# A three-layer graph network on one core: the first two dense phases take their units in pairs

### What is the reference?

```python
h = jnp.maximum(_layernorm(x), 0.0)
x = x + _L0_gnn_ref(h, edge_attr_64, edge_index, ...)   # 2 layers of exphormer_layer
h = jnp.maximum(_layernorm(x), 0.0)
x = x + _L1_gnn_ref(h, edge_index, ...)                 # 1 layer

def exphormer_layer(h, edge_attr, src, dst, p):
    ...                                                  # edge attention -> wV, Z
    h_attn = (wV / (Z + 1e-06)).reshape(n, D)
    h1 = layer_norm(h + (h_attn @ wo + bo), g1, be1)
    ffn = jax.nn.relu(h1 @ w1 + b1) @ w2 + b2
    return layer_norm(h1 + ffn, g2, be2)
```

### What was edited?

In the first two dense phases a pair of units (2,048 nodes, 16 per partition) is loaded, stored and, in the first phase, normalised at once. Its nodes are dealt so that the two centring products of 128x128 become four of 64x64, one for each quarter of the array; the outputs land in the two `psC` banks. Transposes go through one PSUM bank (`psT[1]`), the variance of both units through the other (`psT[0]`), and the orders of all engines are written anew for pairs. `put_steps` changes in all three dense phases, in the third from 7 + 5.6 u to 6 + 4.5 u units; nothing else of the third dense phase changes.

```diff
@@ -26,6 +26,8 @@
 ROWS = 128 * GP
 UNITS = -(-N // ROWS)
 TAIL = (N - (UNITS - 1) * ROWS) // GP
+PAIRS = UNITS // 2
+PAIR_TAIL = (N - (PAIRS - 1) * 2 * ROWS) // (2 * GP)
...
+PAIRED = [("dense", 0), ("dense", 1)]
+AHEAD = 4
...
+def groups(phase):
+
+
+    return PAIRS if phase in PAIRED else units(phase)
...
+def half(pair, k):
+
+
+    return Unit(2 * pair.n + k)
...
-        LG1 = sb("LG1", [128, 512])
+        LG1 = sb("LG1", [128, 2, 512])
         R1 = sb("R1", [128, 2, 512])
         NT = sb("NT", [128, 2, 512])
         HID = sb("HID", [128, 2, 512])
         ZT = sb("ZT", [128, 2, 4, 128])
...
         gain_row = sb("gain_row", [128, D])
         shift_row = sb("shift_row", [128, D])
-        OUT = sb("OUT", [128, 2, GP, D])
-        X2 = sb("X2", [128, 2, GP, D])
+        OUT = sb("OUT", [128, 2, 2 * GP, D])
+        X2 = sb("X2", [128, 2, 2 * GP, D])
         EA = sb("EA", [128, 2, GP, D])
         EAT = sb("EAT", [128, 2, 4, 128])
...
+        def width(ph):
+
+            return 2 * GP if ph in PAIRED else GP
+
+        def mine(buf, ph, u):
+
+            if ph in PAIRED:
+                return buf[:, u.turn % 2, :, :].rearrange("p (g a) d -> p a g d", a=2)[:, u.slot, :, :]
+            return buf[:, u.slot, 0:GP, :]
...
+            def pair_rows(t, pair):
+
+                m = PAIR_TAIL if pair == PAIRS - 1 else 128
+                return t[bass.ds(pair * 2 * ROWS, m * 2 * GP), :].rearrange("(p g) d -> p g d", g=2 * GP)
+
+            def group_rows(t, ph, u):
+
+                return pair_rows(t, u.n) if ph in PAIRED else node_rows(t, u.n, part(ph, u))
...
@@ -408,7 +445,9 @@
                 p, h = part(ph, u), u.slot
 
                 w(sp, x_centred.before(ph, u))
-                if ph[0] == "dense":
+                if ph in PAIRED:
...
+                h = u.slot
+
+                if ph in PAIRED:
+                    w(sp, rows_turned.before(ph, half(u, 1), 4))
+                    sp.dma_start(N0[part(ph, u), h, :, :], pair_rows(normed1, u.n)).then_inc(rows_loaded.sems[h], 16)
...
             def store_rows(ph, u):
                 p, h = part(ph, u), u.slot
-                w(sp, last(ph).done(ph, u))
-                sp.dma_start(node_rows(result[ph[1]], u.n, p), leaving(ph)[p, h, :, :]).then_inc(rows_stored.sems[h], 16)
+                w(sp, last(ph).done(ph, half(u, 1) if ph in PAIRED else u))
+                sp.dma_start(group_rows(result[ph[1]], ph, u), leaving(ph)[p, h, 0:width(ph), :]).then_inc(rows_stored.sems[h], 16)
...
             def put_steps(l):
 
-                first, each = (5, 3.4) if l < 2 else (7, 5.6)
+                first, each = (2, 1.9) if l < 2 else (6, 4.5)
                 return [first + int(each * u) for u in range(EUNITS)]
 
             def update(ph):
                 end = -1 if ph in FFN else 0
+
+                def pairs_(at):
+                    for m in at(5):
+                        (load_x if ph in RAW else load_n)(ph, m)
+                    for m in at(0):
+                        store_rows(ph, m)
+                    if ph in BACK:
+                        for m in at(1):
+                            load_r(ph, m)
 
...
             def square1(ph, u):
-                w(act, centred_ready.done(ph, u))
+                w(act, centred_ready.done(ph, Unit(u.n // 2) if ph in PAIRED else u))
                 act.activation(SQ1[:, u.slot, :], psC[u.slot], ACT.Square, bias=shift1(ph)).then_inc(centred_squared.sem, 1)
 
             def rstd1(ph, u):
 
                 w(act, variance_ready.done(ph, u))
-                act.activation(LG1[:, :], psT[u.slot], ACT.Ln, bias=eps_col).then_inc(variance_logged.sem, 1)
+                act.activation(LG1[:, u.slot, :], psT[0 if ph in PAIRED else u.slot], ACT.Ln, bias=eps_col).then_inc(variance_logged.sem, 1)
                 w(act, variance_logged.done(ph, u))
-                act.activation(R1[:, u.slot, :], LG1[:, :], ACT.Exp, scale=-0.5).then_inc(rstd_ready.sem, 1)
+                act.activation(R1[:, u.slot, :], LG1[:, u.slot, :], ACT.Exp, scale=-0.5).then_inc(rstd_ready.sem, 1)
...
+                def pairs_(at):
+                    for m in at(0):
+                        hidden(ph, half(m, 1))
+                    for m in at(1):
+                        square1(ph, half(m, 0))
+                        square1(ph, half(m, 1))
+                    for m in at(0):
+                        square2(ph, half(m, 0))
+                    for m in at(1):
+                        rstd1(ph, half(m, 0))
+                    for m in at(0):
+                        rstd(ph, half(m, 0), st2, GP, out_squares_summed, out_variance_logged, out_rstd_ready)
+                    if ph in RAW:
+                        for m in at(3):
+                            rstd(ph, m, st0, 2 * GP, x_squares_summed, x_variance_logged, x_rstd_ready)
+                    for m in at(0):
+                        turned_out(ph, half(m, 1))
+                    for m in at(1):
+                        rstd1(ph, half(m, 1))
+                        hidden(ph, half(m, 0))
+                    for m in at(0):
+                        square2(ph, half(m, 1))
+                    if ph in RAW:
+                        for m in at(4):
+                            square0(ph, m)
+                    for m in at(0):
+                        rstd(ph, half(m, 1), st2, GP, out_squares_summed, out_variance_logged, out_rstd_ready)
+                    for m in at(1):
+                        turned_out(ph, half(m, 0))
 
...
-            def front_a(ph, u):
+            def centre_x(ph, u):
 
                 g, h = wide[ph], u.slot
-                sum_x(ph, u)
                 w(dve, x_summed.done(ph, u))
                 dve.scalar_tensor_tensor(out=XM[:, h, 0:g, :], in0=st0[:, h, 0, 0:g].unsqueeze(2).to_broadcast([128, g, D]),
...
+                w(dve, rows_turned.before(ph, half(u, 1), 4) if ph in PAIRED else rows_turned.before(ph, u))
                 dve.scalar_tensor_tensor(out=N0[:, h, 0:g, :], in0=XM[:, h, 0:g, :], scalar=0.0,
                                          in1=st0[:, h, 3, 0:g].unsqueeze(2).to_broadcast([128, g, D]),
...
+            def pair_turned(ph, m, s):
+                w(dve, rows_turned.done(ph, half(m, s)))
+                dve.tensor_copy(HT[:, m.slot, s, :, :].rearrange("p j n -> p (j n)"), psT[1]).then_inc(turned_rows_kept.sem, 1)
...
-                if ph[0] == "dense":
+                if ph in PAIRED:
+                    w(dve, rows_stored.before(ph, Unit(u.n // 2)))
...
+                dve.tensor_tensor(out=mine(N2, ph, u), in0=rows8(psN),
                                   in1=st2[:, h, 3, :].unsqueeze(2).to_broadcast([128, GP, D]), op=ALU.mult
...
-                w(dve, residual_loaded.done(ph, u))
+                w(dve, residual_loaded.done(ph, Unit(u.n // 2) if ph in PAIRED else u))
                 if ph in P1:
                     w(dve, out_normed.done(ph, u))
-                    dve.tensor_tensor(out=NG[:, :, :], in0=N2[:, h, :, :],
+                    dve.tensor_tensor(out=NG[:, :, :], in0=mine(N2, ph, u),
                                       in1=gain_row[:, :].unsqueeze(1).to_broadcast([128, GP, D]), op=ALU.mult
                                           ).then_inc(gain_applied.sem, 1)
-                    dve.tensor_tensor(out=XS[:, :, :], in0=X2[:, h, :, :],
+                    dve.tensor_tensor(out=XS[:, :, :], in0=mine(X2, ph, u),
                                       in1=shift_row[:, :].unsqueeze(1).to_broadcast([128, GP, D]), op=ALU.add
                                           ).then_inc(residual_shifted.sem, 1)
                     w(dve, residual_shifted.done(ph, u))
                     free_out(ph, u)
-                    ins = dve.tensor_tensor(out=OUT[:, h, :, :], in0=NG[:, :, :], in1=XS[:, :, :], op=ALU.add)
+                    ins = dve.tensor_tensor(out=mine(OUT, ph, u), in0=NG[:, :, :], in1=XS[:, :, :], op=ALU.add)
                 else:
                     w(dve, out_turned.done(ph, u))
                     free_out(ph, u)
-                    ins = dve.tensor_tensor(out=OUT[:, h, :, :], in0=rows8(psN), in1=X2[:, h, :, :], op=ALU.add)
+                    ins = dve.tensor_tensor(out=mine(OUT, ph, u), in0=rows8(psN), in1=mine(X2, ph, u), op=ALU.add)
...
+                def pairs_(at):
+                    if ph in RAW:
+                        for m in at(3):
+                            squares0(ph, m)
+                    for m in at(2):
+                        pair_turned(ph, m, 0)
+                    for m in at(0):
+                        squares2(ph, half(m, 0))
+                    if ph in RAW:
+                        for m in at(4):
+                            sum_x(ph, m)
+                    for m in at(1):
+                        norm1(ph, half(m, 0))
+                    for m in at(0):
+                        norm2(ph, half(m, 0))
+                        if ph in P1:
+                            residual(ph, half(m, 0))
```

(166 more changed lines are left out.)

### Where does the old version spend its time?

One profiled execution on the slowest core, in us unless ns is written; L12 is line 12 of the kernel. 1 busy time (PEld: TensorE's weight loads), 2 busy tenths in 40 slices (PEclk: granted clock), 3 DMA queues, 4 the chain that ended last, 5 costly groups with the idle time before them and its releaser, 6 DMA issues.

```text
span 3241.1 us, 34298 instructions
## 1 busy us (share of the span) xinstructions
PE 2530.7 (78%) x9768; PEld 1159.6 (36%) x9768; DVE 2332.6 (72%) x4033; ACT 2006.2 (62%) x3995; POOL 2023.8 (62%) x2069
## 2 busy tenths in 40 slices
PE   5999999968788759999998988772777770396563
PEld 2333333346433223333333753331333330263321
DVE  6888888779866427777776778763999990497552
ACT  3888888855454437887786545442888880373331
POOL 6777774045277767777760005776777567794776
PEclk9999999989898869999998989885999995698786
DMA  2444444255322125666663543221777773463321
GB/s 71 139 137 137 136 137 123 84 160 172 123 80 69 46 80 184 188 181 184 188 184 125 181 142 112 91 77 60 227 226 227 225 215 89 117 199 121 98 94 43
DMA packets 249717, 443.45 MB, mean 137 GB/s; under 512 B 53221, under 2 KB 59711, under 8 KB 249529
## 3 DMA queue, kind: packets, MB, share of 16 engines
q1 hardware_dynamic: 191512, 384.36, 35.8%
q0 software_dynamic: 58016, 56.92, 8.8%
HBM read 274.00 MB, written 169.78 MB: 137 GB/s over the span
## 4 chain that ended last, share of the span: by engine, by line
PE 44%; DVE 18%; issue 17%; POOL 16%; DMA 2%; ACT 1%; SPq 1%; POOLq 1%; DVEq 0%; ACTq 0%
PE banks L1301 7%; PE banks L1309 7%; PE banks L1315 7%; PE banks L1324 6%; PE banks L1320 5%; PE banks L1277 5%; POOL x L631 5%; POOL out_dram L631 4%; POOL normed L631 4%; DVE st L994 3%; POOL GB L620 3%; PE banks L1332 3%; DVE st L1009 2%; DVE N L1018 2%; DVE NT L1037 2%
## 5 line engine op out<-in xcount | busy, mean ns | idle before, releaser
L1277 PE MATMUL banks<-ident,N 128*128 128x128 f32 x2076 | 319.9, 284 | 330.7 <-POOL N L651 144.5
L620 POOL DMA_INDIRECT GB<-x,gidx x400 | 381.4, 953 | 169.5 <-issue 118.5
L620 POOL DMA_INDIRECT GB<-normed,gidx x400 | 402.5, 1006 | 131.0 <-issue 121.8
L1277 PEld LDWEIGHTS banks<-ident,N 128*128 128x128 f32 x2076 | 244.3, 144 | 635.4 <-issue 376.3
L620 POOL DMA_INDIRECT GB<-in_x_dram,gidx x400 | 388.1, 970 | 132.3 <-issue 132.3
L712 ACT ACTIVATE SQ<-banks,vec 128x512 f32<-128x512 f32 x369 | 251.9, 683 | 332.3 <-PE banks L1304 215.2
L1309 PE MATMUL banks<-SQ,mean 128*128 128x512 f32 x738 | 423.8, 657 | 10.7 <-ACT SQ L712 10.7
L1301 PE MATMUL banks<-HT,center 128*128 128x512 f32 x492 | 293.8, 681 | 140.8 <-DVE HT L1026 134.2
L1058 DVE TENSOR_TENSOR N<-banks,st 128x512 f32<-128x512 f32 x246 | 169.7, 690 | 275.0 <-ACT st L708 203.4
L724 ACT ACTIVATE HID<-banks,vec 128x512 f32<-128x512 f32 x492 | 309.4, 679 | 56.4 <-PE banks L1315 56.4
L994 DVE TENSOR_REDUCE st<-X 128x8 f32<-128x512 f32 (+1 forms) x246 | 192.8, 784 | 150.2 <-DMA X<-ends 120.2
(11 more groups left out here) (157 smaller groups left out, 4753.0 us busy)
## 6 DMA issues: line engine op xcount, KB each, us to landing
X<-in_x_dram SPq DMA_DIRECT2D x194, 256.0 KB, 2.7
X<-x SPq DMA_DIRECT2D x194, 256.0 KB, 2.7
ends<-GB SPq DMA_DIRECT2D x75, 512.0 KB, 4.1
X<-ends SPq DMA_DIRECT2D x50, 512.0 KB, 4.1
normed<-N SPq DMA_DIRECT2D x97, 256.0 KB, 2.0
N<-normed SPq DMA_DIRECT2D x97, 256.0 KB
x<-OUT SPq DMA_DIRECT2D x97, 256.0 KB, 2.2
out_dram<-OUT SPq DMA_DIRECT2D x97, 256.0 KB, 3.2
```

Of the source, the lines that this page charges most:

```text
L620: pool.indirect_dma_start(out=GB[:, slot, g, :], out_offset=None, in_=table[l][:, :], in_offset=bass.IndirectOffsetOnAxis(ap=gidx[:, u, g: ...
L1277: ins = pe.transpose(to[:, 128 * j:128 * j + 128], rows[:, h, g0 + 2 * j:g0 + 2 * j + 2, :].rearrange("p g d -> p (g d)"), ident[:, :])
```

### How long did it take before?

| | before |
|---|---|
| median of 3 runs | 3247.16 us |
| profiled execution, and its span | 3242.97 us, 3241.1 us |
| busy PE, DVE, ACT, POOL | 78%, 72%, 62%, 62% |
| gather of layer 0, first and last start | 24.5 to 533.3 us |
| gather of layer 1, first and last start | 1169.6 to 1693.0 us |
| gather of layer 2, first and last start | 2244.8 to 2785.4 us |
| last residual sum of the third dense phase starts | 2682.6 us |

### What was expected?

The prediction took TensorE's own stream, without waits, as the bound of the first two dense phases. Gains of 48 + 45 - 15 + 36 = 114 us gave 3,133 us, range 3,095 to 3,185.

### Faster or slower?

The kernel now needs 10.6% more time.

| | before | changed |
|---|---|---|
| median of 4 runs | 3247.67 us | 3590.51 us |
| ratio, 95% interval | | 1.1061 (1.1045 to 1.1077) |
| span of the profiled execution | 3241.1 us | 3584.7 us |
| start to first gather of layer 1 | 1169.6 us | 1118.3 us (-51.3) |
| from there to first gather of layer 2 | 1075.2 us | 1509.0 us (+433.8) |

The account below looks back on a forecast made before the run.

Parts of the forecast that it names:

- A pair of the first dense phase takes 11.3 us, 48 us off: First dense phase: four quarter-array products cost about 1.1 us against 2.1 for two centrings; pairs fall from 12.3 to 11.3 us.
- A pair of the second dense phase takes 10.9 us, 45 us off: Second dense phase: the same cheaper centring takes pairs from 11.8 to 10.9 us, about 45 us off over 49 pairs.
- the waits that pairs bring at 15 us: First two dense phases: some 15 us lost to single banks of transposes and variances and to filling and draining in pairs.
- The way to the other side: First two dense phases: halves interlock through single banks, pairs take 13.5 us, ending at about 3,350 us; chance of slower 0.04.
- The gather of the second layer caps that phase: Second layer: its gather, 523 us long, would cap a faster second dense phase.
- Earlier puts take 36 us off the third layer: Third dense phase: puts 4.5 units apart instead of 5.6 keep up with the gather, removing about 36 of 41.7 us idle.

### Why was the prediction wrong?

The main cause of the loss is an order in SyncE's queue. In the second dense phase its loop over pairs issues the load of rows five pairs on, then the store of this pair, then the load of the next pair's residual. The rows' buffer is free only when TensorE has transposed the second half of the pair three ahead, which comes late in the next period; so the residual's load, queued behind that wait, was issued some 3 us after VectorE had become ready to use it, and landed 6 us later. VectorE waited 443 us for it over the phase, and a pair took 20.5 us instead of about 11. With nothing turned but the order, the residual's load first, the wait fell to 10 us, a pair to 11.24 us and the kernel from 3590.5 to 3127.0 us, 0.9655 of the kernel before (0.9631 to 0.9678). Loading rows four pairs ahead instead of five, with the residual still last, gave 3228.7 us; moving only the store from ahead of the residual's load gave 3540.8 us. So the rows' wait holds most of the loss and the store's wait a smaller part.

Point by point:

- *A pair of the first dense phase takes 11.3 us, 48 us off.* Right in mechanism and nearly in size. Four quarter-array products held the chain for 1.02 us, where two whole centrings had taken 2.1 us, and a pair took 11.0 us instead of 12.3 us; the layer was 51.3 us shorter. 49 pairs at 1.3 us would make some 65 us; where the rest went was not followed up. The Trainium skill (TensorEngine Tiling (Array Packing), Tiling Modes) says that the array can be run as four independent tiles of 64x64. This trace agrees: the four products, eight instructions, took 1.02 us together, about as long as one whole centring before (1.06 us).
- *A pair of the second dense phase takes 10.9 us, 45 us off.* This is the step that failed. It took TensorE's own stream as the bound of the new kernel, as it had been of the old, and priced the waits that pairs bring at 15 us for both phases together. The order in which SyncE issues loads and stores, each with its wait, had no term; a pair took 20.5 us and the layer became 433.8 us longer. With the residual's load first, most pairs took 10.99 us, the mean was 11.24 us and the layer was 22.9 us shorter than before. So TensorE's stream was nearly right and the term of 45 us still too large.
- *The way to the other side is an interlock through the single banks of transposes and variances, at about 3,350 us.* An interlock came, but not that one. The first dense phase uses the same banks and ran without a wait in TensorE's chain, and the second does too once the load is moved. The real one runs through SyncE and could be read from the diff: each load's wait has to be followed to the engine and the period that release it.
- *The gather of the second layer caps that phase.* It did not get to. Its wait of 402.8 us was a consequence: slots are put at fixed steps of SyncE's loop, which ran at half speed. In the kernel with the residual first the gather waits for no put, and the phase is TensorE's.
- *Earlier puts take 36 us off the third layer.* Right: 38.9 us, and the gather's 41.7 us of idle time are gone. That the steps of the puts did it rests on these waits and on nothing else having changed in the third dense phase; no run changed the steps alone.

The sum of 3,133 us is what the change takes with the residual's load moved (3127.0 us); it was not what the change as written takes. Even there the close agreement is partly luck: the three layers gained 55.1, 22.9 and 41.8 us, where the prediction had 48, 45 and 36 us and took 15 us off.

The loss had a second part inside it. Behind each wait TensorE had been idle for about 8 us, and in the pair read in the trace the first two steps then ran at the lower level of its clock: 2.08 us for the network's first product and 1.91 us for the centring, against 1.06 and 1.02 us in the first dense phase. That is 1.9 us of the 9.3 us that a pair lost (20.5 against 11.24 us); in some two pairs of five the step behind them took longer too. These are the trace's rows; no run separated the clock from the wait.

### What carries over to other kernels?

In the traces here SyncE issued its transfers in the order of its program, so every wait ahead of a load became a wait of that load. When a loop is regrouped, write down for each load the event that releases each issue ahead of it and the period in which that event falls, and compare it with the period in which the load is used; here a load of rows five pairs ahead into two buffers held back all that stood behind it (20.5 us a pair), and four pairs ahead it did so much less (13.2 us). A term that was right for one phase is not carried to the next phase without this check, since here the phase without a residual gained and the phase with one lost more than eight times as much.

### What did the runs show of the hardware?

Here a transfer's place in the queue mattered more than its landing time. In one pair read in each trace, a residual of 512 KB landed 6.20 us after its issue in the changed kernel, where VectorE had waited 9.33 us when it came, and 8.81 us after it, behind a put, in the kernel that issued it first, where VectorE waited 1.4 us.

The granted clock followed the waits. It was 1.00 over 1150 to 1600 us with the residual's load first, 0.75 over 1200 to 1600 us with only the store moved behind the residual's load, and in the changed kernel over 1200 to 1600 us it was 0.80:

```profile
1200.00:1600.00 400.00, 246.68 (x916) 88.83 (x916) 175.51 (x267) 179.01 (x344) 158.95 (x160) 0.80 0.32 101
```

TensorE shows 247 us busy of 400 here, but part of that is the same work at 1.2 instead of 2.4 GHz, so the busy share hides how far the engine was from its bound.
